# One-hot rows of four chunks from one broadcast comparison, in the three edge aggregations of a graph network kernel

## The chip, the cores and the metric

The kernel runs on one core of a Trainium2 chip. The core has TensorE (PE, matrix products into PSUM), VectorE (DVE), ScalarE (ACT), GpSimd (POOL) and SyncE (SP), which run side by side and meet at semaphores; transfers go through 16 DMA engines. The metric is the device time of one execution in microseconds (us); lower is better.

## The reference

Two rounds over 3125 nodes with 256 features and 50000 edges sorted by `dst`. Each round adds a graph step, a linear attention and a block of experts to `x`. What the change touches is the sum over edges, which stands in the reference three times:

```python
neigh = jax.ops.segment_sum(vals[:, None] * x[cols], rows, num_segments=N)   # twice, in round one
msgs = h_all[edge_types, src]
messages = jax.ops.segment_sum(msgs, dst, num_segments=node_repr.shape[0])   # once, in round two
```

For every edge a row of 256 numbers is fetched by an index, and the rows with the same target are added up.

## The kernel before

The edges are sorted on the chip by the tile of 128 nodes that they end in, and cut into chunks of 128 edges, each with one target tile. There are 416 slots for chunks, 13 turns of `CH` = 32; the last of them hold padding. `IDX` has the row to fetch for every edge, `LOC` its place (0 to 127) within the target tile, `TIL` the start of that tile. Each of the three aggregations does this for slot `s` of turn `i`:

- GpSimd issues one indirect DMA (`gather`, L486 to L494) that fetches 128 rows of a table into `ring[:, s]`. It is generated by software on GpSimd and reads its indices from `idxb` in SBUF. It waits once for each 8 slots (`PART`), until VectorE has copied the indices there (`indices`, L580).
- VectorE makes a one-hot matrix 128x128 in `hot[:, s % 16]` (`onehot`, L720): `iota` compared with the column of `LOC` that belongs to the chunk. It is made `HOTS` = 16 slots ahead of its use.
- TensorE waits for the one-hot matrix, the gathered rows and a free bank, and multiplies them into PSUM (L1409). One product in fp32 is two passes.
- VectorE waits for the product and adds it to the target tile in `AGG` or `X` (L744).

All this is code in a fixed order on each engine; nothing schedules it. In the same loops other work is put beside it at fixed slots: aggregations 0 and 1 carry the attention of round one and the sorting of the edges for round two (`column`, L666: one VectorE comparison in fp16 at L674 at every odd slot, ScalarE work at L1074, L1081 and L1082, products at L1297), aggregation 2 carries the attention output of round two (L806 on VectorE). On VectorE the order within a slot is: the add, the work beside it, `column`, the one-hot matrix for 16 slots later and, every eighth slot, the next indices. The three aggregations are separated by barriers of all engines and by other stages.

Gathers and matrices are counted in semaphores: `hot_ready` goes up by one for each matrix, `gathered[s]` by 16 for each transfer, `summed` for each product and `added` for each add.

Of the kernel before, what the change touches and what calls it, by code (L numbers as in the profile page):

```python
# [16 lines left out]
P = 128  # L17
# [9 lines left out]
CH = 32  # L27
PART = 8
HOTS = 16
LOADS = 8  # L30
UNIT = CH // 2
NCH = (E + NT * (P - 1)) // P
TURNS = (NCH + CH - 1) // CH
SLOTS = TURNS * CH
# [31 lines left out]
ALU = mybir.AluOpType  # L66
ACT = mybir.ActivationFunctionType
AX = mybir.AxisListType
ds = bass.ds
# [52 lines left out]
def turns(eng):  # L122

    with eng.Fori(0, TURNS - 1) as i:
        yield i, 2
    yield TURNS - 1, 1
# [12 lines left out]
def beside(work, i, tiles_here, s):  # L139

    u = s // UNIT
    if u < tiles_here and s % UNIT in work:
        work[s % UNIT](i * 2 + u, u)


def program(nc, T, out):
    with ExitStack() as ctx:
        def sb(name, shape, dt=F32):
            return ctx.enter_context(nc.sbuf_tensor(name, shape, dt))

        def sem(name):
            return ctx.enter_context(nc.semaphore(name))
# [18 lines left out]
        LOC = [sb(f"LOC{i}", [P, SLOTS]) for i in range(2)]  # L171
# [8 lines left out]
        iota = sb("iota", [P, SLOTS])  # L180
# [6 lines left out]
        def view(arena, at, shape):  # L187
            n = 1
            for k in shape:
                n *= k  # L190
            v = arena[:, at:at + n]
            if len(shape) == 2:
                return v.rearrange("p (a b) -> p a b", b=shape[1])
            if len(shape) == 3:
                return v.rearrange("p (a b c) -> p a b c", b=shape[1], c=shape[2])
            return v
# [53 lines left out]
        ring = view(WA, 0, (CH, ROW))  # L250
        hot = view(WA, CH * ROW, (HOTS, P))

# [70 lines left out]
        idx_ready, hot_ready = sem("idx_ready"), sem("hot_ready")  # L323
# [207 lines left out]
        def _(dve):  # L531
# [48 lines left out]
            def indices(n, i, q):  # L580

                dve.tensor_copy(idxb[:, q * PART:(q + 1) * PART], IDX[n][:, ds(i * CH + q * PART, PART)]  # L582
                                ).then_inc(idx_ready, 1)
# [82 lines left out]
            def column(n, c, free, A, R, shared):  # L666


                q, r, hi, lo = (moves[n][0:EP, ds(c + EC * k, 1)] for k in range(4))
                dve.wait_ge(perm_used, free)  # L670
                if not shared:
                    dve.tensor_scalar(A[0:EP, 0:P], iota16[0:EP, 0:P], q, hi, ALU.is_equal, ALU.mult)
                    dve.tensor_scalar(A[0:EP, P:2 * P], iota16[0:EP, 0:P], q, lo, ALU.is_equal, ALU.mult)
                dve.tensor_scalar(R[0:EP, :], iota16[0:EP, :], r, None, ALU.is_equal).then_inc(perm_ready, 1)  # L674
# [17 lines left out]
            with dve.Fori(0, EC // (COLS * ROUNDS)) as i:  # L692
                for m in range(COLS * ROUNDS):
                    c, s = i * (COLS * ROUNDS), m % COLS
# [22 lines left out]
            barrier()  # L717


            def onehot(n, i, s):  # L720

                dve.tensor_scalar(hot[:, s % HOTS, :], iota[:, 0:P], LOC[n][:, ds(i * CH + s, 1)], None, ALU.is_equal  # L722
                                  ).then_inc(hot_ready, 1)

            def aggregate(layer, dst, stride, cols, banks, work, after=None):
                n, parts = (0 if layer < 2 else 1), CH // PART
                if layer:
                    for q in range(parts):
                        indices(n, 0, q)
                for s in range(HOTS):  # L730
                    onehot(n, 0, s)
                for i, here in turns(dve):
                    for s in range(CH):
                        at = i * CH + (SLOTS * layer + s)
                        if s % LOADS == 0:
                            _, starts = nc.values_load_multi_w_load_instructions(
                                TIL[n][0:1, ds(i * CH + s, LOADS)], engines=[mybir.EngineType.DVE], min_val=0, max_val=NT * stride,
                                skip_runtime_bounds_check_because="the sort writes the starts of its tiles, of which there are NT + 1")
                        dve.wait_ge(summed, at + 1)
                        dve.wait_ge(added, at + PSB)  # L740
                        if after and s % UNIT == after[0] + 1 and s // UNIT < here:
                            dve.wait_ge(after[1], i * 2 + (s // UNIT + READY))
                        a = dst[:, ds(starts[s % LOADS], cols)]
                        dve.tensor_tensor(a, a, bank[banks[s % len(banks)]][:, 0:cols], ALU.add).then_inc(added, 1)  # L744
                        beside(work, i, here, s)
                        if layer < 2 and s % 2 and not (layer == 1 and here == 1):

                            c = i * CPT + (C0 * layer + s // 2)
                            column(1, c, c + (EC + COLS - HCOLS + 1), permA1[s // 2 % HCOLS], permR1[s // 2 % HCOLS], True)
                        if s + HOTS < CH:  # L750
                            onehot(n, i, s + HOTS)
                        elif here == 2:
                            onehot(n, i + 1, s + HOTS - CH)
                        if s % PART == PART - 1 and here == 2:
                            indices(n, i + 1, s // PART)

# [80 lines left out]

            st.link(dve.memset(AGG[:, :], 0.0))
            aggregate(0, AGG, DS, DS, [0, 1], {6: kv_bias, 9: k_feature})
            dve.wait_ge(S["kv_done"], 1)  # L840
            for h in range(2):
# [10 lines left out]
            barrier()  # L852
            barrier()
            aggregate(1, AGG, DS, D, [0, 1], {3: q_bias, 5: q_feature, 9: q_normalise, 14: q_out})
            moved(1, bank[6], bank[7])
            barrier()
# [25 lines left out]
            for g, T_, next_T in groups(dve):  # L882
                st.turn(g, 5)
                dve.wait_ge(S["ffn_gate_products"], g + 1)
                n = T_ * NE
# [68 lines left out]
            barrier()  # L954

            aggregate(2, X, D, D, [0, 1, 4, 5], {6: x_plus}, (6, S["attn1_added"]))
            dve.wait_ge(added, 3 * SLOTS + PSB)
            all_moments()
# [78 lines left out]
            for c, s, before, _, _ in chunks(dve):  # L1037
                at, span = (0, 1) if isinstance(c, int) and c == 0 else (c - 1, 2)
# [241 lines left out]
        def _(pe):  # L1280
# [11 lines left out]
            def column(c, b, A, R, shared):  # L1292
                pe.wait_ge(perm_ready, c + 1)
                if shared is not None:
                    pe.wait_ge(place_ready, shared + len(away))
                for k in range(2):
                    mm = pe.matmul(bank[b + k][:, 0:SLOTS], A[0:EP, k * P:(k + 1) * P], R[0:EP, :], start=False, stop=False)  # L1297
                mm.then_inc(perm_used, 1)
# [15 lines left out]
            for n in range(2):  # L1314
                starts(n, EP, NT, SLOTS)
                if n == 0:
# [3 lines left out]
                    with pe.Fori(0, EC // (COLS * ROUNDS)) as i:  # L1320
                        for m in range(COLS * ROUNDS):
                            u, s = divmod(m, COLS)
# [79 lines left out]
            def aggregate(layer, cols, banks, work):  # L1402
                for i, here in turns(pe):
                    for s in range(CH):
                        at = i * CH + (SLOTS * layer + s)
                        pe.wait_ge(hot_ready, at + 1)
                        pe.wait_ge(gathered[s], i * 16 + (TURNS * layer + 1) * 16)
                        pe.wait_ge(added, at + (1 + PSB - len(banks)))
                        pe.matmul(bank[banks[s % len(banks)]][:, 0:cols], hot[:, s % HOTS, :], ring[:, s, 0:cols],  # L1409
                                  start=True, stop=True).then_inc(summed, 1)  # L1410
                        beside(work, i, here, s)
                        if layer < 2 and s % 2 and not (layer == 1 and here == 1):

                            if s > 1:
                                m = s // 2 - 1
                                column(i * CPT + (EC + C0 * layer + m), 6, permA1[m % HCOLS], permR1[m % HCOLS],
                                       i * CPT + (EC // COLS * len(SHARED) + C0 * layer + m + 1))
                            if s == CH - 1:
                                m = s // 2
                                column(i * CPT + (EC + C0 * layer + m), 6, permA1[m % HCOLS], permR1[m % HCOLS],  # L1420
                                       i * CPT + (EC // COLS * len(SHARED) + C0 * layer + m + 1))
# [23 lines left out]
            for h in range(2):  # L1445
                pe.matmul(bank[4 + h][:, 0:D + 2], zeros[:, 0:P], zeros[:, 0:D + 2], start=True, stop=False)
            aggregate(0, DS, [0, 1], {1: kv_T, 4: kv_products, 12: kv_sums})
            for h in range(2):
                mm = pe.matmul(bank[4 + h][:, 0:D + 2], zeros[:, 0:P], zeros[:, 0:D + 2], start=False, stop=True)
# [180 lines left out]
            for c, s, _, b, uses in chunks(pe):  # L1630
                at, span = (0, 1) if isinstance(c, int) and c == 0 else (c - 1, 2)
# [46 lines left out]
```

## Time and profile before

| | us |
|---|---|
| median of 3 runs | 3398.29 |
| lowest, highest | 3396.81, 3398.45 |
| the profiled execution | 3397.45 |
| its span in the trace | 3395.7 |
| busy in the span: PE, DVE, POOL, ACT | 2751.1, 1762.2, 1350.6, 1167.9 |

Aggregation 0 runs from 371 to 879 us of the span, aggregation 1 from 978 to 1514, aggregation 2 from 2485 to 3020. The rest is sorting, dense layers and experts.

How to read the views. A page of the profile has groups of instructions by line, engine and tile: busy time, the mean of one in ns, then the idle time of the engine just ahead of them and what ended it. The view of one line lists durations and what its engine waited for. The timeline has one row for an instruction: start, duration, engine, line, what it writes and reads, and in brackets the idle time of its engine ahead of it. Instructions of one kind in a row are merged into one row with their number behind the x. Records of VectorE instructions in a row overlap by nearly 0.1 us. "Issue" is idle time in which the engine waited for nothing that the trace shows. Where an engine waits for several semaphores at once, the trace names the one that came last by its own records, which can be the wrong one.

### The profile page before, as it was taken

Reading aid. Unit: us, or ns where it says so; the run is one execution under the profiler, and the core shown is the slowest. Engines: PE = TensorE matmul, PEld = TensorE weight load, DVE = VectorE, ACT = ScalarE, POOL = GpSimd, SP = SyncE. Lnnn points to the kernel's source line nnn. Section 1 sums busy time; section 2 is a strip of 40 time slices with the busy share of each in tenths; the row PEclk is TensorE's granted clock in tenths of the full one; section 3 lists DMA queues with packets and bytes.
Section 4 is the critical chain, followed back from the end, with each engine's and each line's share of the span. In section 5 each row is a group of like instructions: output and inputs, shape, how many; then the busy total and the mean of one; then the engine's idle time right before and its main releaser. Section 6 shows DMA issues by size and latency. Waiting matters only on the chain. (4 is left out here: it accounts for less than half of the span.)

```text
span 3395.7 us, 50393 instructions
## 1 busy us (share of the span) xinstructions
PE 2751.1 (81%) x9903; PEld 1544.2 (45%) x9904; DVE 1762.2 (52%) x5676; ACT 1167.9 (34%) x2690; POOL 1350.6 (40%) x1374
## 2 busy tenths in 40 slices
PE   0894587777868878879999999899968777766997
PEld 0221344444544444446555556544434433345554
DVE  7999876666347666743122222333345555545322
ACT  1893465555335555522333332332300000011221
POOL 0003377777137777750000000000057777731554
PEclk9997799999889999989999999999977777757999
DMA  3001133333223333352000000022223333364332
GB/s 121 0 0 47 51 105 106 106 105 105 29 85 105 103 104 104 103 110 91 0 0 0 0 0 0 22 90 91 94 78 104 105 104 105 104 145 137 52 53 38
DMA packets 133672, 246.42 MB, mean 73 GB/s; under 512 B 25472, under 2 KB 88315, under 8 KB 133371
## 3 DMA queue, kind: packets, MB, share of 16 engines
q0 software_dynamic: 70656, 178.26, 20.6%
q1 hardware_dynamic: 62971, 67.64, 6.0%
q8 instruction: 17, 0.28, 0.0%
q14 instruction: 28, 0.23, 0.0%
HBM read 200.72 MB, written 46.02 MB: 73 GB/s over the span
## 5 line engine op out<-in xcount | busy, mean ns | idle before, releaser
L1409 PE MATMUL bank<-WA 128*128 128x256 f32 (+1 forms) x2496 | 924.8, 464 | 331.5 <-issue 119.7
L492 POOL DMA_INDIRECT WA<-table,idxb x832 | 801.2, 963 | 700.2 <-DVE idxb L582 449.3
L492 POOL DMA_INDIRECT WA<-hall,idxb x416 | 396.9, 954 | 1107.7 <-DVE idxb L582 981.2
L1409 PEld LDWEIGHTS bank<-WA 128*128 128x128 f32 x2496 | 441.3, 213 | 765.3 <-DVE WA L722 423.4
L744 DVE TENSOR_TENSOR AGG<-AGG,bank 128x258 f32 (+1 forms) x832 | 350.0, 421 | 330.9 <-PE bank L1409 321.4
L1297 PE MATMUL bank<-RA 125*128 125x416 f16 x1600 | 393.8, 345 | 47.0 <-DVE RA L674 34.8
L722 DVE TENSOR_SCALAR WA<-iota,LOC 128x128 f32<-128x128 f32 x1248 | 383.9, 311 | 0.3
L744 DVE TENSOR_TENSOR X<-X,bank 128x256 f32 x416 | 174.9, 421 | 255.4 <-PE bank L1409 248.3
L1197 ACT ACTIVATE RA<-bank,sc 128x512 f32<-128x512 f32 (+1 forms) x224 | 163.7, 732 | 363.8 <-PE bank L1485 239.3
L1081 ACT ACTIVATE RA<-RA,WA,IDX 125x128 f16<-125x128 f16 x400 | 197.2, 493 | 216.0 <-PE bank L1297 145.4
L870 DVE SCALAR_TENSOR_TENSOR X<-bank,RA,X 128x256 f32 (+1 forms) x200 | 83.5, 477 | 355.7 <-PE bank L1503 355.7
L1297 PEld LDWEIGHTS bank<-RA 125*128 125x128 f16 x1600 | 125.3, 98 | 253.2 <-DVE RA L674 116.9
L1082 ACT ACTIVATE RA<-RA,WA,LOC 125x128 f16<-125x128 f16 x400 | 191.3, 478 | 0.0
L1503 PE MATMUL bank<-WA,RA 128*128 128x256 f32 x800 | 182.5, 380 | 6.7 <-DVE X L870 6.7
L1331 PE MATMUL bank<-ident,RA 128*128 128x128 f32 x836 | 162.3, 300 | 26.4 <-ACT RA L1252 12.8
L1485 PE MATMUL bank<-RA,WA 128*128 128x512 f32 (+1 forms) x448 | 183.0, 554 | 0.1
L1494 PE MATMUL bank<-RA,WA 128*128 128x512 f32 (+1 forms) x448 | 181.8, 548 | 0.0
L1562 PE MATMUL bank<-WA,RA 128*128 128x512 f32 x400 | 179.7, 592 | 0.0
L1503 PEld LDWEIGHTS bank<-WA,RA 128*128 128x128 f32 x800 | 150.9, 190 | 46.3 <-issue 23.0
L1150 ACT COPY RA<-bank 128x256 f32<-128x256 f32 x25 | 9.3, 372 | 471.1 <-PE bank L1331 471.1
L1331 PEld LDWEIGHTS bank<-ident,RA 128*128 128x128 f32 x836 | 114.7, 157 | 115.7 <-issue 85.6
L1074 ACT ACTIVATE RA<-iota,WA 125x128 f16<-125x128 f16 x400 | 155.9, 390 | 0.0
(301 smaller groups left out, 3277.1 us busy)
## 6 DMA issues: line engine op xcount, KB each, us to landing
hall<-RA SPq DMA_DIRECT2D x24, 1024.0 KB, 4.4
WA<-table,idxb POOLq DMA_INDIRECT x832, 2.8
WA<-in_L_ffn_W SPq DMA_DIRECT2D x16, 512.0 KB
WA<-hall,idxb POOLq DMA_INDIRECT x416, 2.8
table<-XN SPq DMA_DIRECT2D x2, 3200.0 KB, 13.3
WA<-in_L_ffn_W SPq DMA_DIRECT2D x16, 256.0 KB
table<-XN SPq DMA_DIRECT2D x1, 3250.0 KB, 11.4
X<-in_x SPq DMA_DIRECT2D x1, 3072.0 KB
```

Source lines behind the costliest of these rows:

```text
L492: pool.indirect_dma_start(out=ring[:, s, 0:cols], out_offset=None, in_=table, in_offset=bass.IndirectOffsetOnAxis(ap=idxb[:, s:s + 1], axis=0)
L722: dve.tensor_scalar(hot[:, s % HOTS, :], iota[:, 0:P], LOC[n][:, ds(i * CH + s, 1)], None, ALU.is_equal).then_inc(hot_ready, 1)
L744: dve.tensor_tensor(a, a, bank[banks[s % len(banks)]][:, 0:cols], ALU.add).then_inc(added, 1)
L1081: act.activation(A[0:EP, 0:P], y[0:EP, :], ACT.Relu, bias=hi, scale=minus[n][0][0:EP, ds(c, 1)])
L1082: act.activation(A[0:EP, P:2 * P], y[0:EP, :], ACT.Relu, bias=lo, scale=minus[n][1][0:EP, ds(c, 1)]).then_inc(place_ready, 1)
L1297: mm = pe.matmul(bank[b + k][:, 0:SLOTS], A[0:EP, k * P:(k + 1) * P], R[0:EP, :], start=False, stop=False)
L1331: mm = pe.transpose(dst[:, k * P:(k + 1) * P], src[:, k * P:(k + 1) * P], ident[:, :])
L1409: pe.matmul(bank[banks[s % len(banks)]][:, 0:cols], hot[:, s % HOTS, :], ring[:, s, 0:cols], start=True, stop=True).then_inc(summed, 1)
L1485: mm = pe.matmul(bank[2 + m][:, 0:W], w1[:, e, k, m * P:(m + 1) * P], xg[:, k, 0:W], start=(k == 0), stop=(k == 1))
L1494: mm = pe.matmul(bank[m][:, 0:W], w2[:, e, k, m * P:(m + 1) * P], h1[e % 2][:, k, 0:W], start=(k == 0), stop=(k == 1))
L1503: mm = pe.matmul(bank[4 + j // 2][:, (j % 2) * D:(j % 2 + 1) * D], h2[e % 2][:, k, j * P:(j + 1) * P], wo[:, e, k, :], start=(k == 0), sto ...
L1562: mm = pe.matmul(bank[2 + q][:, :], xT[s][:, k, :], wr[:, k, q * 512:(q + 1) * 512], start=(k == 0), stop=(k == 1))
```

## The change

A new constant `HB` = 4. VectorE makes the matrices of four slots in one instruction: `iota` and four columns of `LOC`, each read through a broadcast (a stride of zero), are compared into `hot[:, s % 16 : s % 16 + 4]`. It is a `tensor_tensor` of 512 elements per partition with both inputs in SBUF, where before there were four `tensor_scalar` of 128 elements. It is issued after the add of slots 3, 7, 11 and so on, for the four slots 16 ahead of these four. `hot_ready` goes up once for four slots, and TensorE waits for it at each fourth slot.

```diff
--- before.py
+++ after.py
@@ -27,6 +27,7 @@
 CH = 32
 PART = 8
 HOTS = 16
+HB = 4
 LOADS = 8
 UNIT = CH // 2
 NCH = (E + NT * (P - 1)) // P
@@ -717,9 +718,10 @@
             barrier()
 
 
-            def onehot(n, i, s):
-
-                dve.tensor_scalar(hot[:, s % HOTS, :], iota[:, 0:P], LOC[n][:, ds(i * CH + s, 1)], None, ALU.is_equal
+            def onehots(n, i, s):
+
+                dve.tensor_tensor(hot[:, s % HOTS:s % HOTS + HB, :], iota[:, 0:P].unsqueeze(1).to_broadcast([P, HB, P]),
+                                  LOC[n][:, ds(i * CH + s, HB)].unsqueeze(2).to_broadcast([P, HB, P]), ALU.is_equal
                                   ).then_inc(hot_ready, 1)
 
             def aggregate(layer, dst, stride, cols, banks, work, after=None):
@@ -727,8 +729,8 @@
                 if layer:
                     for q in range(parts):
                         indices(n, 0, q)
-                for s in range(HOTS):
-                    onehot(n, 0, s)
+                for s in range(0, HOTS, HB):
+                    onehots(n, 0, s)
                 for i, here in turns(dve):
                     for s in range(CH):
                         at = i * CH + (SLOTS * layer + s)
@@ -747,10 +749,12 @@
 
                             c = i * CPT + (C0 * layer + s // 2)
                             column(1, c, c + (EC + COLS - HCOLS + 1), permA1[s // 2 % HCOLS], permR1[s // 2 % HCOLS], True)
-                        if s + HOTS < CH:
-                            onehot(n, i, s + HOTS)
-                        elif here == 2:
-                            onehot(n, i + 1, s + HOTS - CH)
+                        if s % HB == HB - 1:
+                            first = s - (HB - 1) + HOTS
+                            if first < CH:
+                                onehots(n, i, first)
+                            elif here == 2:
+                                onehots(n, i + 1, first - CH)
                         if s % PART == PART - 1 and here == 2:
                             indices(n, i + 1, s // PART)
 
@@ -1403,7 +1407,8 @@
                 for i, here in turns(pe):
                     for s in range(CH):
                         at = i * CH + (SLOTS * layer + s)
-                        pe.wait_ge(hot_ready, at + 1)
+                        if s % HB == 0:
+                            pe.wait_ge(hot_ready, i * (CH // HB) + (SLOTS * layer + s) // HB + 1)
                         pe.wait_ge(gathered[s], i * 16 + (TURNS * layer + 1) * 16)
                         pe.wait_ge(added, at + (1 + PSB - len(banks)))
                         pe.matmul(bank[banks[s % len(banks)]][:, 0:cols], hot[:, s % HOTS, :], ring[:, s, 0:cols],
```

VectorE in the loop of aggregation 2, around slots 2 and 3 (`bank4` and `bank5` have their products). Before:

```order
L740 REGISTER_ALU [waits summed]
L744 ISA [waits added]
L744 TENSOR_TENSOR X<-X,bank4 128x256
L722 ISA
L722 TENSOR_SCALAR WA<-iota,LOC1 128x128
L740 REGISTER_ALU [waits summed]
L744 ISA [waits added]
L744 TENSOR_TENSOR X<-X,bank5 128x256
L722 ISA
L722 TENSOR_SCALAR WA<-iota,LOC1 128x128
```

The same place of the changed kernel:

```order
L742 REGISTER_ALU [waits summed]
L746 ISA [waits added]
L746 TENSOR_TENSOR X<-X,bank4 128x256
L742 REGISTER_ALU [waits summed]
L746 ISA [waits added]
L746 TENSOR_TENSOR X<-X,bank5 128x256
L723 ISA
L723 TENSOR_TENSOR WA<-iota,LOC1 128x512
```

The comparison of slot 2 is gone, and the one behind the add of slot 3 is four times as wide and of another kind.

TensorE in the last turn of aggregation 2, slots 24 to 28. Before:

```order
L1409 MATMUL bank0<-WA 128x256 [waits added,gathered24,hot_ready]
L1409 MATMUL bank1<-WA 128x256 [waits added,gathered25,hot_ready]
L1409 MATMUL bank4<-WA 128x256 [waits added,gathered26,hot_ready]
L1409 MATMUL bank5<-WA 128x256 [waits added,gathered27,hot_ready]
L1409 MATMUL bank0<-WA 128x256 [waits added,gathered28,hot_ready]
```

The same of the changed kernel:

```order
L1414 MATMUL bank0<-WA 128x256 [waits added,gathered24,hot_ready]
L1414 MATMUL bank1<-WA 128x256 [waits added,gathered25]
L1414 MATMUL bank4<-WA 128x256 [waits added,gathered26]
L1414 MATMUL bank5<-WA 128x256 [waits added,gathered27]
L1414 MATMUL bank0<-WA 128x256 [waits added,gathered28,hot_ready]
```

Three of four waits for `hot_ready` are gone; the products and their other waits stand where they stood.

## Rows read from the trace of the kernel before

**Rows 1.** The page's costliest groups: the one-hot comparisons.

```profile
L722 DVE TENSOR_SCALAR WA<-iota,LOC 128x128 f32<-128x128 f32 x1248 | 383.9, 311 | 0.3
```

**Rows 2.** View of line L1409, TensorE's products: idle until (us, times).

```profile
  DVE WA L722: 541.4, 698
...
  DMA WA<-table,idxb: 70.8, 68
```

**Rows 3.** View of line L492, the gathers: GpSimd idle until (us, times).

```profile
  DVE idxb L582: 1430.6, 10
  issue: 377.3, 1238
```

**Rows 4.** Timeline of GpSimd: first gather after aggregation 0's stall; aggregation 2's ends.

```profile
385.08 0.95 POOL L492 DMA_INDIRECT WA<-table,idxb  x1 [43.77 <-DVE idxb L582]
...
2486.21 1.01 POOL L492 DMA_INDIRECT WA<-hall,idxb  x1 [981.21 <-DVE idxb L582]
...
3008.63 0.95 POOL L492 DMA_INDIRECT WA<-hall,idxb  x1 [0.30 <-issue]
```

**Rows 5.** Windows: length, busy PE, PEld, DVE, ACT, POOL; clock, DMA share, GB/s.

```profile
3005.00:3010.00 5.00, 3.02 (x7) 1.24 (x6) 1.26 (x3) 0.00 (x0) 3.67 (x4) 0.50 0.99 76
```

**Rows 6.** Timeline: two-input VectorE instructions ahead of a gather.

```profile
318.04 1.05 DVE L633 TENSOR_TENSOR_SCAN AGG<-WA,small,zeros 125x400 f32<-125x400 f32 x1
318.40 1.45 POOL L492 DMA_INDIRECT WA<-table,idxb  x1 [0.30 <-issue]
...
724.72 0.43 DVE L770 SCALAR_TENSOR_TENSOR RA<-RA 128x256 f32<-128x256 f32 x1
724.80 1.17 POOL L492 DMA_INDIRECT WA<-table,idxb  x1 [0.30 <-issue]
```

**Rows 7.** Timeline: a VectorE instruction that starts just behind a gather.

```profile
2700.20 0.95 POOL L492 DMA_INDIRECT WA<-hall,idxb  x1 [0.30 <-issue]
2700.22 0.28 DVE L722 TENSOR_SCALAR WA<-iota,LOC 128x128 f32<-128x128 f32 x1
```

**Rows 8.** Groups by shape: comparisons of two broadcast inputs, 640 and 280 elements.

```profile
L1012 DVE TENSOR_TENSOR RA<-iota,RA 128x640 f32<-128x640 f32 x10 | 8.2, 819 | 0.5 <-PE bank L1609 0.5
...
L1014 DVE TENSOR_TENSOR RA<-iota,RA 128x280 f32<-128x280 f32 x10 | 4.4, 442 | 0.0
```

**Rows 9.** Timeline: the 16 comparisons that open aggregation 0.

```profile
370.59 3.23 DVE L722 TENSOR_SCALAR WA<-iota,LOC 128x128 f32<-128x128 f32 x16
```

**Rows 10.** Timeline, aggregation 0: first and last fourth comparison close ahead of a gather.

```profile
387.49 0.28 DVE L722 TENSOR_SCALAR WA<-iota,LOC 128x128 f32<-128x128 f32 x1
387.60 0.99 POOL L492 DMA_INDIRECT WA<-table,idxb  x1 [0.30 <-issue]
...
843.43 0.28 DVE L722 TENSOR_SCALAR WA<-iota,LOC 128x128 f32<-128x128 f32 x1
843.56 0.97 POOL L492 DMA_INDIRECT WA<-table,idxb  x1 [0.30 <-issue]
```

**Rows 11.** The same of aggregation 1.

```profile
1008.27 0.28 DVE L722 TENSOR_SCALAR WA<-iota,LOC 128x128 f32<-128x128 f32 x1
1008.45 0.96 POOL L492 DMA_INDIRECT WA<-table,idxb  x1 [0.30 <-issue]
...
1474.94 0.28 DVE L722 TENSOR_SCALAR WA<-iota,LOC 128x128 f32<-128x128 f32 x1
1475.04 1.00 POOL L492 DMA_INDIRECT WA<-table,idxb  x1 [0.30 <-issue]
```

**Rows 12.** The same of aggregation 2.

```profile
2499.68 0.28 DVE L722 TENSOR_SCALAR WA<-iota,LOC 128x128 f32<-128x128 f32 x1
2500.10 0.95 POOL L492 DMA_INDIRECT WA<-hall,idxb  x1 [0.30 <-issue]
...
2993.06 0.28 DVE L722 TENSOR_SCALAR WA<-iota,LOC 128x128 f32<-128x128 f32 x1
2993.54 0.95 POOL L492 DMA_INDIRECT WA<-hall,idxb  x1 [0.30 <-issue]
```

## The prediction

> **What bounds the kernel now.** I read the groups of the page first, then the views of the two lines that feed the aggregations, then the timeline of GpSimd against VectorE. The one-hot comparisons take 384 us of VectorE in 1248 instructions [rows 1]. The view of the products says that TensorE sat idle 541 us until such a comparison came, and only 71 us until gathered rows came [rows 2]. That is the reading to be careful with: a comparison is made 16 slots ahead of its product, so it can't be what came last; the same product waits for its gathered rows, and those are the likelier releaser.
>
> The view of the gathers settles it. GpSimd waited for VectorE's indices 10 times in all, at the starts of aggregations for the most part, and 1238 times it went from one gather to the next with 377.3 / 1238 = 0.305 us of issue between [rows 3]. In aggregation 2 the first of 416 gathers starts at 2486.21 and the last at 3008.63 [rows 4]: (3008.63 - 2486.21) / 415 = 1.259 us each, which is 0.954 us of the instruction and 0.305 us of issue. GpSimd never rests there, so the aggregations go at its pace, about 1.26 us a slot, and TensorE and VectorE follow. In aggregation 0 the ring is full at the start, and GpSimd stands still until 385.08, when the indices for the second turn come; from then on it is the pace there too. Only the last dozen slots, padding, are set by something else: with the DMA engines at 0.99 and 76 GB/s [rows 5], the rows land later than GpSimd issues them. No comparison is made in the second half of the last turn, so this stretch covers nothing of what follows.
>
> **What is removed and added on VectorE.** 1248 comparisons go. In a row of 16 they take 3.23 us [rows 9], 0.20 us each once the overlap of the records is taken off. 312 broadcast comparisons come. The same kind of instruction, an equality of two broadcast SBUF inputs, takes 819 ns for 640 elements and 442 ns for 280 [rows 8], or 1.047 ns an element; for 512 that is 819 - 128 x 1.047 = 685 ns, call it 0.69 us, and 0.61 us in a row. VectorE is relieved of 1248 x 0.20 - 312 x 0.61 = 59 us. All of it lies beside the gathers: TensorE, VectorE and their waits have time to spare within 1.26 us a slot, and the indices are written some twenty slots before GpSimd needs them. So the relief is worth nothing, except in the opening of aggregation 0, where 16 comparisons stand ahead of the first add and GpSimd waits for the indices behind it: 3.2 us become 4 x 0.61 + 0.08 = 2.5, a gain of 0.7 us, if TensorE, whose first product now waits for a comparison of 0.69 us, isn't later by as much (bounds 0 and 0.7; I take -0.7). The waits that TensorE drops, 936 of them, had long been satisfied: nothing. An add or a column that comes while the long comparison runs is up to 0.4 us later, and TensorE with it; the cover is the slack in the slot and the indices' lead, and without it each would cost up to that 0.4.
>
> **What the new instruction does to GpSimd.** This is the term that decides. A gather of 0.95 us is longer when a VectorE instruction with two SBUF inputs is already running as it starts. A scan of 1.05 us that started at 318.04 ended at 319.09; the gather that started at 318.40 took 1.45 us, 0.50 more [rows 6]. A 0.43 us instruction on two SBUF tensors started at 724.72 and ended at 725.15; the gather of 724.80 took 1.17, 0.22 more [rows 6]. In both the gather loses what is left of the VectorE instruction at its start, 0.69 and 0.35 us, less 0.19 and 0.13. It looks as if the gather wants to read its indices 0.13 to 0.19 us in, and has to wait for the end. An instruction that starts 0.02 us behind the gather's start doesn't hurt it [rows 7], and over the three aggregations none that started later than 0.08 us ahead of the gather did. The price of one comparison of 0.69 us that starts x ahead of the next gather is then 0.69 - x - 0.16 for x from 0.08 to 0.53 us, and nothing otherwise: at most 0.45.
>
> Where does it start? It stands behind the add of each fourth slot, as the old comparison of that slot did, and the add follows the gather's landing; a gather that is late shifts its own landing and all behind it, so the phase should stay as it is. I took the fourth comparisons of each loop, 100 in each aggregation, and x from the next gather's start. Aggregation 0: 31 within the window, the first with x = 0.11, the last with 0.13 [rows 10], mean price 0.28: 8.7 us. Aggregation 1: 17, the first 0.18, the last 0.10 [rows 11], mean 0.35: 5.9 us. Aggregation 2: 53, the first 0.42, the last 0.48 [rows 12], mean 0.117: 6.2 us. Together 20.8 us. With 0.19 in place of 0.16 it is 17.7, with 0.13 it is 24.3. If the phases came out even instead, 0.45 / 1.26 of 312 instructions would pay 0.225 each: 25 us.
>
> Against this, the old short comparisons cost a little too, where they started close ahead of a gather: 0.99, 0.97 and 1.00 us in place of 0.95 in three of these rows [rows 10, 11]. There are 57 such cases at about 0.03: -1.7 us. At the openings of aggregations 1 and 2 GpSimd starts into the row of comparisons; now the first gather of aggregation 2 loses 0.06, 1.01 us [rows 4], with long ones at most 0.45 for each of two gathers. I take +0.3 each, +0.6.
>
> The Trainium skill has a rule that speaks against the main term. Its page SBUF — State Buffer, section Who interferes with whom, says that a VectorE instruction with two SBUF inputs holds only the read side of the port pair shared with GpSimd, and infers that generating descriptors needs the write side, which is held by the two-port modes, the old `tensor_scalar` among them. By that inference the change would free GpSimd rather than hold it, and the sum would be the second rival's; the trace disagrees, with 0.50 and 0.22 us lost behind two-input instructions, presumably since an indirect gather also reads its indices.
>
> **The sum.** 20.8 - 1.7 - 0.7 + 0.6 = +19.0 us. On the profiled execution's 3397.45 us (span 3395.7) that is 3416.5; it lay 0.8 us below the median of the runs, so I say 3417. By the two bounds for the release and even phases: 3413 to 3422; with phases that move, 3408 to 3428.
>
> **The rivals.** First, VectorE really is what TensorE waits for, as rows 2 say literally. Then the relief of 59 us would come off the end: about 3339. For it: the 541 us. Against it: the lead of 16 slots and GpSimd's unbroken row. It decides as soon as GpSimd shows waits for indices in the middle of an aggregation. 4 in 100, with anything else that ends over 0.2% below.
>
> Second, the comparison doesn't hold the gathers: a plain `tensor_tensor` behaves otherwise than the scan, or the lighter VectorE lets it start outside the window. What is left is -1.7 - 0.7, or 3395. For it: it is a phase effect, and in aggregations 0 and 1 over two thirds of the fourth comparisons miss the window now. Against it: two kinds of two-input instruction obey one law. With hits under 9 us counted here, 19 in 100.
>
> Third, the phases draw into the window, so that every comparison is paid at the mean of 0.225: 312 x 0.225 = 70 us, less 1.8 for the rest: 3466. For it: in aggregation 2 half of them are in it. Against it: the shift should leave the phase alone. 6 in 100.
>
> **How the numbers follow.** The forecast has 71 in 100, 3417 with its own range of 3408 to 3428. A measurement can tell about 0.2%, 6.8 us, from no change, so the second rival is no change. Slower 0.71 + 0.06 = 0.77, the same 0.19, faster 0.04. The range for 8 in 10 reaches down to 3394, to take in the second rival, and up to 3440 for phases worse than counted.
>
> **What would show it.** The comparison at 0.68 to 0.70 us, 312 of them, and VectorE's busy time for them 215 us for 384. The mean gather in aggregation 2 at 0.954 + 6.2 / 416 = 0.969 us, with single ones up to 1.4, and these only where a comparison started 0.08 us or more ahead. The row of gathers longer by 6 to 9 us in each aggregation, the stages between unchanged. If gathers stay at 0.954, the law is wrong for this instruction; if GpSimd has new waits for indices, the pace has gone over to VectorE or TensorE, and the whole sum with it.

## The result

| | median us | lowest to highest |
|---|---|---|
| before | 3397.55 | 3396.14 to 3398.45 |
| changed | 3430.26 | 3429.02 to 3431.17 |

The changed kernel is slower: the ratio is 1.0097, with a 95% interval of 1.0085 to 1.011, or 32.7 us. Its profiled execution took 3429.02 us, its span is 3427.3.

The groups of the page of the changed kernel (line numbers are one to four higher than before; columns as in [rows 1]):

```profile
L493 POOL DMA_INDIRECT WA<-table,idxb x832 | 824.2, 991 | 699.2 <-DVE idxb L583 449.6
L493 POOL DMA_INDIRECT WA<-hall,idxb x416 | 408.2, 981 | 1108.8 <-DVE idxb L583 984.8
L723 DVE TENSOR_TENSOR WA<-iota,LOC 128x512 f32<-128x512 f32 x312 | 212.9, 685 | 0.0
```

The comparisons did what they were made for: 212.9 us of VectorE where there were 383.9 [rows 1], at 685 ns each. But the gathers, 0.95 us each before [rows 4], now take 0.981 us in the mean in aggregation 2 and 0.991 in the other two. The view of the gathers says that GpSimd is as busy without a break as before, only slower:

```profile
  DVE idxb L583: 1434.3, 22
  issue: 373.7, 1226
```

Against [rows 3] twelve of its pauses have changed their name from issue to indices, but the idle time on indices grew by 3.7 us, 0.31 each: it is the ordinary pause between two gathers with another label, not a new wait.

Where the time went can be read from the first and the last gather of each aggregation (in aggregation 0 the 33rd and the last):

| us | aggregation 0 | 1 | 2 |
|---|---|---|---|
| before | 483.7 | 524.9 | 522.4 |
| changed | 491.2 | 540.3 | 533.7 |
| difference | +7.6 | +15.5 | +11.3 |

That is +34.3 us. The stall of GpSimd in aggregation 0 (first to 33rd gather) is shorter by 1.7 us. The sum is +32.6, and the two profiled spans differ by 31.6: nothing else in the kernel has a share that can be told from the 1 to 3 us by which the other stages differ between profiled executions.

And this is how a single gather loses it. The timeline of the changed kernel, aggregation 1:

```profile
1073.83 0.69 DVE L723 TENSOR_TENSOR WA<-iota,LOC 128x512 f32<-128x512 f32 x1
1073.90 1.43 POOL L493 DMA_INDIRECT WA<-table,idxb  x1 [0.30 <-issue]
```

The comparison has 0.62 us left as the gather starts, and the gather takes 0.48 us more than 0.95. A comparison that starts only 0.03 us ahead does the same:

```profile
1329.01 0.68 DVE L723 TENSOR_TENSOR WA<-iota,LOC 128x512 f32<-128x512 f32 x1
1329.04 1.47 POOL L493 DMA_INDIRECT WA<-table,idxb  x1 [0.30 <-issue]
```

The 300 comparisons of the three loops (the other 12 open the aggregations) follow this one by one: where one starts 0.03 to 0.56 us ahead of a gather, the gather is longer by what is left of the comparison less 0.128 us, the smallest such difference being 0.124 and the largest 0.132; none of the 169 others lengthens the gather behind it by over 0.025 us. That is 31 of 100 comparisons in aggregation 0 with 8.8 us, 40 in aggregation 1 with 15.0 and 60 in aggregation 2 with 11.4: 35.2 us. The openings of aggregations 1 and 2 add 2.0, and the old short comparisons, which had held gathers a little, no longer do.

### The profile page after: what moved, and what is told of

It is laid out like the page before. It is cut to its first block and busy times, and to the rows that moved or that the text cites. A ratio compares the mean times of both kernels' runs of the same rounds, so it can differ in the third digit from the quotient of the medians.

```text
span 3427.3 us, 47969 instructions
## 1 busy us (share of the span) xinstructions
PE 2797.6 (82%) x9903; PEld 1565.2 (46%) x9904; DVE 1681.4 (49%) x4740; ACT 1167.9 (34%) x2690; POOL 1384.5 (40%) x1374
## 5 line engine op out<-in xcount | busy, mean ns | idle before, releaser
L1414 PE MATMUL bank<-WA 128*128 128x256 f32 (+1 forms) x2496 | 955.1, 479 | 319.4 <-DMA WA<-table,idxb 152.1
L493 POOL DMA_INDIRECT WA<-table,idxb x832 | 824.2, 991 | 699.2 <-DVE idxb L583 449.6
L493 POOL DMA_INDIRECT WA<-hall,idxb x416 | 408.2, 981 | 1108.8 <-DVE idxb L583 984.8
L1414 PEld LDWEIGHTS bank<-WA 128*128 128x128 f32 x2496 | 449.1, 216 | 772.4 <-issue 331.7
L723 DVE TENSOR_TENSOR WA<-iota,LOC 128x512 f32<-128x512 f32 x312 | 212.9, 685 | 0.0
## 6 DMA issues: line engine op xcount, KB each, us to landing
table<-XN SPq DMA_DIRECT2D x1, 3250.0 KB, 11.4
```

Of the source, the lines that this page charges most:

```text
L493: pool.indirect_dma_start(out=ring[:, s, 0:cols], out_offset=None, in_=table, in_offset=bass.IndirectOffsetOnAxis(ap=idxb[:, s:s + 1], axis=0)
L723: dve.tensor_tensor(hot[:, s % HOTS:s % HOTS + HB, :], iota[:, 0:P].unsqueeze(1).to_broadcast([P, HB, P]), LOC[n][:, ds(i * CH + s, HB)].u ...
```

## The experiments

Theory 1: a long VectorE instruction with two inputs in SBUF, running as a gather starts, keeps that gather from reading its indices until it ends. Theory 2: the harm is the lump, four comparisons at once, behind which adds, columns and indices are late. Theory 3: any long VectorE instruction holds a gather, whatever it reads. Each kernel was timed beside the kernel before on the same chip, and the differences below are against those runs (median of before 3394.6 us for the first four kernels, 3392.9 for the last three).

**Four short comparisons in the place of the long one.**

```diff
-                dve.tensor_tensor(hot[:, s % HOTS:s % HOTS + HB, :], ...
+                for k in range(HB):
+                    ins = dve.tensor_scalar(hot[:, s % HOTS + k, :], iota[:, 0:P], LOC[n][:, ds(i * CH + s + k, 1)], None, ALU.is_equal)
+                ins.then_inc(hot_ready, 1)
```

> The changed kernel's order, but each broadcast comparison is four tensor_scalar comparisons of 128 elements one behind the other (the old instructions, after every fourth add, hot_ready once for four). Theory 1, a single long instruction with two SBUF inputs holds the gather that starts during it: each of the four is 0.28 us and a gather can get in between, so at most 0.15 us a hit; gathers of aggregation 2 back to 0.954 to 0.957 us, time 3394 to 3398 us (before, less the 2.0 us of the shorter opening of aggregation 0 where that comes from the order). Theory 2, the delay comes from doing four comparisons in a lump (columns, adds and indices behind it late): the lump of four is 0.8 us, longer than the 0.69 of the change, so 3425 to 3435 us as changed.

3397.77 us, +3.2, ratio 1.0009 (1.0 to 1.0018). Its gathers, by shape:

```profile
L493 POOL DMA_INDIRECT WA<-table,idxb x832 | 805.7, 968 | 699.7 <-DVE idxb L583 452.2 <-issue 247.5
L493 POOL DMA_INDIRECT WA<-hall,idxb x416 | 397.8, 956 | 1106.1 <-DVE idxb L583 979.6 <-issue 126.5
```

The order of the change and a lump that is longer than its own (0.87 us for four, where the long comparison takes 0.69) cost a tenth of what the change costs, and the interval reaches down to no change. Theory 2 is out. It came out some 3 us above what theory 1 had expected. The reason is that a row of four gives four chances to start just ahead of a gather: 72, 72 and 31 gathers are longer than 0.965 us in the three aggregations, where before it was 26, 47 and 7, but each by little.

**The same long comparison, with `iota` read from PSUM.** A bank is idle in aggregation 1 (5) and in aggregation 2 (6), none in aggregation 0, which stays as changed.

```diff
+            grid = [iota[:, 0:P], bank[5][:, 0:P], bank[6][:, 0:P]]
...
-                dve.tensor_tensor(hot[:, s % HOTS:s % HOTS + HB, :], iota[:, 0:P].unsqueeze(1).to_broadcast([P, HB, P]),
+                dve.tensor_tensor(hot[:, s % HOTS:s % HOTS + HB, :], grid[layer].unsqueeze(1).to_broadcast([P, HB, P]),
...
+                if layer:
+                    st.link(dve.tensor_copy(grid[layer], iota[:, 0:P]))
```

> The changed kernel, but in aggregations 1 and 2 the broadcast comparison reads iota from an idle PSUM bank (copied there once per aggregation), so that it has one input in SBUF; aggregation 0 is as changed. Theory 1: no gather is held by a comparison any more in these two, although it is as long as before (0.68 to 0.70 us): gathers of aggregation 2 at 0.954 us, and 13.0 + 11.4 us of the change's loss and under 1 us of the openings come back: 3404 to 3407 us. Theory 3, any long VectorE instruction with an SBUF output does it: 3428 to 3432 us. The phases of the comparisons against the gathers in aggregation 1 tell besides whether the order alone moved them (36 of 100 inside the window again) or the held gathers did (about 17 of 100 as before).

3398.23 us, +3.6, ratio 1.001 (1.0001 to 1.0019). The groups by shape, comparison and gathers:

```profile
L493 POOL DMA_INDIRECT WA<-hall,idxb x416 | 396.2, 953 | 1106.9 <-DVE idxb L583 980.7 <-issue 126.2
L725 DVE TENSOR_TENSOR WA<-bank,LOC 128x512 f32<-128x512 f32 x208 | 141.6, 683 | 0.1
```

The comparison is as long as it was, 683 ns, and 54 of the 100 in aggregation 2 start within the window ahead of a gather, but no gather there takes more than 0.965 us. Theory 3 is out, theory 1 stands. The time is below the 3404 to 3407 us expected: the kernel before was itself 2.9 us faster in this series, and the expectation left out what the old comparisons had cost, 2.5 us in these two aggregations (below). From first to last gather, aggregation 1 takes 523.0 us and aggregation 2 521.8, both less than before; aggregation 0, still with two inputs in SBUF, 489.8.

**Two columns at a time, and eight.** Only the constant differs.

```diff
-HB = 4
+HB = 2
```

> HB = 2: 624 broadcast comparisons of 256 elements, two SBUF inputs. Theory 1: each 0.42 us, so a gather is held only where one starts 0.08 to 0.29 us ahead of it, by 0.42 - x - 0.125, 0.22 at most and 0.11 in the mean; at even phases 624 x 0.21 / 1.26 x 0.11 = 11 us, so 3397.5 + 11 - 1.7 - 1 = 3406 us, 3400 to 3412 with the phases open. Theory 2 (a lump of two): a third of the way from one to four, 3408 us, with no gather lengthened.

3404.16 us, +9.6, ratio 1.0026 (1.0016 to 1.0037): within the 3400 to 3412 expected, and gathers are lengthened, so theory 2 fails here too.

```diff
-HB = 4
+HB = 8
```

> HB = 8: 156 broadcast comparisons of 1024 elements. Theory 1: 685 + 512 x 1.047 ns = 1.22 us each, nearly a gather's period, so held where one starts 0.08 to 1.10 us ahead, 0.51 us in the mean and 1.0 at most; at even phases 156 x 1.02 / 1.26 x 0.51 = 64 us, so 3397.5 + 64 - 4 = 3458 us, 3435 to 3480 with the phases open. If instead VectorE's total time is what counts, it falls again (156 x 1.14 = 178 us for 190) and the time is 3425 to 3430 us.

3475.64 us, +81.0, ratio 1.0237 (1.0223 to 1.0251). The comparisons and the gathers of aggregation 2 with two columns, then with eight, by shape:

```profile
L493 POOL DMA_INDIRECT WA<-hall,idxb x416 | 402.1, 966 | 1106.5 <-DVE idxb L583 980.3 <-issue 126.1
L723 DVE TENSOR_TENSOR WA<-iota,LOC 128x256 f32<-128x256 f32 x624 | 259.2, 418 | 0.0
```

```profile
L493 POOL DMA_INDIRECT WA<-hall,idxb x416 | 422.5, 1016 | 1107.8 <-DVE idxb L583 981.3 <-issue 126.5
L723 DVE TENSOR_TENSOR WA<-iota,LOC 128x1024 f32<-128x1024 f32 x156 | 189.7, 1218 | 0.1
```

VectorE has the least to do with eight columns (189.7 us), and the kernel is slowest. One case in the timeline of eight:

```profile
2691.49 1.22 DVE L723 TENSOR_TENSOR WA<-iota,LOC 128x1024 f32<-128x1024 f32 x1
2691.83 1.71 POOL L493 DMA_INDIRECT WA<-hall,idxb  x1 [0.30 <-issue]
```

0.88 us were left and the gather took 0.76 more. Over all held gathers of the loops, the rest less the loss is 0.126 to 0.128 us in the mean with two, four and eight columns alike. With two columns, 97 of 600 are paid (13.1 us in all), with eight 145 of 150 (82.6 us; even phases had given 64). In the kernel with two columns the first gather of aggregation 2 was held besides by the opening row of eight comparisons: it took 2.91 us.

**Eight columns, with `iota` from PSUM** in aggregations 1 and 2, as above.

> HB = 8 with iota read from an idle PSUM bank in aggregations 1 and 2 and from SBUF in aggregation 0. Theory 1 (a long instruction with two SBUF inputs holds the gather): the comparisons are 1.22 us long as with HB = 8 from SBUF, yet no gather of aggregation 2 is over 0.97 us and the pace there is 1.257 to 1.259 us a slot; of the 81 us that HB = 8 cost over before, only aggregation 0's part stays, about 24 us: 3415 to 3422 us where before has 3395. Theory 3 (length alone): 3465 to 3476 us.

3413.86 us, +20.9, ratio 1.0061 (1.0045 to 1.0076). By shape:

```profile
L493 POOL DMA_INDIRECT WA<-hall,idxb x416 | 396.3, 953 | 1107.1 <-DVE idxb L583 985.2 <-issue 121.9
L725 DVE TENSOR_TENSOR WA<-bank,LOC 128x1024 f32<-128x1024 f32 x104 | 126.5, 1218 | 0.1
```

A comparison of 1.218 us, almost a gather's period, and not one gather of aggregation 2 above 0.96. From first to last gather aggregation 0 takes 508.4 us, +24.7 against before; the other two 522.7 and 521.8, as with four columns. The length costs nothing once one input has left SBUF.

**The comparisons of before in aggregation 0, four columns from PSUM in the other two.**

```diff
-HB = 4
+HB = (1, 4, 4)
...
+                if layer == 0:
+                    dve.tensor_scalar(hot[:, s % HOTS, :], iota[:, 0:P], LOC[n][:, ds(i * CH + s, 1)], None, ALU.is_equal
+                                      ).then_inc(hot_ready, 1)
+                    return
```

> Aggregation 0 exactly as in the kernel before (one tensor_scalar per slot); aggregations 1 and 2 with one broadcast comparison for four slots, iota read from PSUM. Theory 1: aggregation 0 as before (483.7 us from its 33rd to its last gather), aggregation 1 523.0 us and aggregation 2 521.8 us between first and last gather where before has 524.9 and 522.4: 2 to 3 us below before, about the smallest difference that can be told. If VectorE's relief had a worth of its own, more than that.

3390.47 us, -2.5, ratio 0.9994 (0.9985 to 1.0003). Nominally the fastest of all, and the 2 to 3 us that were expected, but the interval includes no change. The aggregations: 483.4, 522.8 and 521.8 us.

**One comparison per slot, from PSUM**: the order of before, aggregation 0 as before. `HB = (1, 1, 1)` in the kernel above.

> One comparison per slot in the order of the kernel before; in aggregations 1 and 2 it is a tensor_tensor with iota from PSUM, about 0.28 us, so it holds no gather. This measures the term for what the old comparisons cost the gathers by themselves (1.7 us in all): aggregation 1 shorter by 0.5 to 1.3 us, aggregation 2 by 0.3, the time the same as before within 2 us. It tells too which part of the phases in aggregation 1 belongs to the order of VectorE: with the old order about 17 of the 100 fourth comparisons should start 0.08 to 0.53 us ahead of a gather, with the order of the change 30.

3391.70 us, -1.2, ratio 0.9996 (0.9987 to 1.0005). The aggregations: 483.4, 523.0 and 521.8 us. So the old short comparisons, `tensor_scalar` with `iota` and the column of `LOC` both in SBUF, had cost aggregations 1 and 2 1.9 and 0.6 us by themselves, more than the 0.5 to 1.3 and 0.3 expected. This is read from the spans, which agree within 0.4 us in the four kernels that read `iota` from PSUM; the difference in the time itself can't be told from none.

The two last kernels also answer what moved the phases. Of the 100 fourth comparisons of aggregation 1, so many start 0.07 to 0.53 us ahead of a gather (about the window of the forecast), and so many 0.03 to 0.56 us (the window in which the long comparison held every gather):

| | order on VectorE | gathers held | 0.07 to 0.53 | 0.03 to 0.56 |
|---|---|---|---|---|
| before | old | hardly | 17 | 24 |
| one per slot from PSUM | old | no | 18 | 28 |
| four from PSUM in 1 and 2 | new | no | 31 | 34 |
| the same, 0 as before | new | no | 37 | 38 |
| the change | new | yes | 38 | 40 |

It is the order. With the comparison of the slot before gone, VectorE comes to that of slots 15 and 31 about 0.15 us sooner. Before, these began within 0.06 us of the start of a gather in 22 of 25 cases, 11 times just ahead of it and 11 times just behind; in the new order they begin 0.09 to 0.25 us ahead of it in 24 of 25 (the last but one row) and 0.05 to 0.30 us in 22 of 25 (the change). The held gathers themselves shift nothing, since all that follows a gather shifts with it.

## Why the prediction was right, and where it was off

The forecast was 3417 us, +19.5 on the median; measured were 3430, +32.7, within the range and of the sign that was forecast, by the mechanism that was forecast, but outside the forecast's own 3408 to 3428. Step by step:

- **The bound**, that the aggregations go at GpSimd's pace and not at that of VectorE, as a literal reading of [rows 2] would have it: right. With eight columns VectorE works least and the kernel is slowest. In the changed kernel the same view names the comparison for 12.2 us only, where it had 541.4, though a comparison is now made 13 to 16 slots ahead of its product and was made 16 ahead before.
- **The length of the comparison**, 685 ns from [rows 8]: right, 685.
- **The law of the price** from the two cases in [rows 6]: right in form. The constant was mis-sized: I took 0.16 between 0.13 and 0.19; all comparisons of four kernels give 0.13, and at the phases of before that makes the 20.8 us 23.7. The 0.19 came from a scan: all 23 scans that were running as a gather started, over the nine traces, give 0.185 to 0.196, so it is a constant of the scan's own and says nothing of a comparison. Why it differs is not shown.
- **The window's near edge** at 0.08 us: wrong, and by a little the largest part of the miss (6.1 us). I wrote that no comparison that started later than 0.08 us ahead had held a gather. The trace of before has ten that did, from 0.058 us on:

```profile
1191.33 0.28 DVE L722 TENSOR_SCALAR WA<-iota,LOC 128x128 f32<-128x128 f32 x1
1191.39 1.05 POOL L492 DMA_INDIRECT WA<-table,idxb  x1 [0.30 <-issue]
```

  Of the short comparisons that started 0.03 to 0.09 us ahead, 12 held the gather and 39 did not; the long ones held it each time from 0.03 us on. With this edge the phases of before give 11.6, 9.9 and 8.2 us, 29.8 in place of 23.7.
- **The phases stay as they are**: wrong too. I argued only that a late gather shifts its followers with it, which held, and forgot that three comparisons of four were being taken out of VectorE's order. Against those 11.6, 9.9 and 8.2 us, 8.8, 15.0 and 11.4 were measured: 5.4 us more in all, most of it in aggregation 1, where the comparisons of slots 15 and 31 had stood around the start of a gather and came to stand ahead of it. In aggregation 0 the new phases saved 2.8 us; the forecast had foreseen neither sign.
- **The openings of aggregations 1 and 2**: I took +0.6 us with 0.45 as the most for one gather. It was +2.0. The first gather of aggregation 1 in the changed kernel:

```profile
985.12 2.50 DVE L723 TENSOR_TENSOR WA<-iota,LOC 128x512 f32<-128x512 f32 x4
985.77 2.67 POOL L493 DMA_INDIRECT WA<-table,idxb  x1 [110.56 <-DVE idxb L583]
```

  The comparisons end at 987.62, the gather took 1.7 us more than 0.95: it waited for the row, not for one of its members. In aggregation 2 the same row held the first gather at 1.43 us only, where 1.01 stood in [rows 4], so a gather does get in between two of them at times. With `iota` from PSUM, the same place:

```profile
984.03 2.48 DVE L725 TENSOR_TENSOR WA<-bank,LOC 128x512 f32<-128x512 f32 x4
984.35 0.95 POOL L493 DMA_INDIRECT WA<-table,idxb  x1 [110.74 <-DVE idxb L583]
```

- **The old comparisons' own cost**, -1.7 us in all: -2.5 us in aggregations 1 and 2 alone, by the spans with the comparison from PSUM in the old order. Somewhat too small.
- **VectorE's relief is worth nothing but -0.7 us at the opening of aggregation 0**: the stall there is shorter by 1.7 us. The opening row is 0.7 us shorter, as forecast, but the kernel with four short comparisons, whose row is as long as ever, has 1.6 of the 1.7. What the forecast left out is TensorE's clock. From 376 to 380 us of the span it was at its lower level, 1.2 GHz, before and at its upper one, 2.4 GHz, in the changed kernel (length, busy PE, PEld, DVE, ACT, POOL, then the clock; before first):

```profile
376.00:380.00 4.00, 4.00 (x8) 2.17 (x7) 1.92 (x7) 2.03 (x5) 0.00 (x0) 0.50 0.02 6
```

```profile
376.00:380.00 4.00, 4.00 (x16) 2.40 (x15) 2.06 (x7) 2.05 (x5) 0.00 (x0) 1.00 0.02 4
```

  The granted clock rose from 0.50 to 1.00 at 380.0 us before and at 376.0 in the changed kernel. Four products 512 wide that stand ahead of the add of slot 5 took 3.04 us before and 1.88 here, 1.2 us less. The other kernels agree: with the old order in aggregation 0 the clock rose at 379.6 and 380.2 us, with the new one, four short comparisons included, at 374.9 to 376.3. This is the one place where GpSimd waits for VectorE and TensorE, so it shows in the time. What in the new order brings the clock up sooner wasn't tried.

The Trainium skill's inference (SBUF — State Buffer, Who interferes with whom) that `tensor_tensor` leaves descriptor generation alone, since that needs only the write side, does not carry over to an indirect gather as a whole: 131 gathers in the loops of the changed kernel were held by one. For the later part of a gather the traces agree with it: the 112 comparisons of the changed kernel that started 0.45 to 0.72 us behind the start of a gather took 0.68 to 0.69 us like all others, where the old `tensor_scalar` in that place took 0.40 us in the mean and up to 0.52, for 0.28 elsewhere. The same section's plain rule, that an instruction with two SBUF inputs contends with a GpSimd instruction that reads SBUF and one with at most one such input doesn't outside the two-port modes, agrees with every run here, down to the 0.95 us gathers beside comparisons of 1.218 us from PSUM.

## What to carry to other kernels

Where GpSimd issues gathers without a break and sets the pace, judge a VectorE instruction by what it reads and how long it runs, not by VectorE's total: here 171 us less of VectorE's busy time went with 33 us more of the kernel's. Fusing short instructions into one long one with two SBUF inputs widens the window in which it can catch a gather and raises the price of each catch, so the cost grows faster than the length (+10, +33, +81 us for two, four, eight columns); one input moved to an idle PSUM bank takes it all away. And when an estimate rests on where two engines' instructions meet to within 0.1 us, taking anything out of the order of one of them is enough to move it: count the phases again for the new order, or take even phases as the middle of the estimate and leave room on both sides. With the edge of 0.03 us and the 0.128 us measured here, even phases would give some 16, 33 and 67 us for two, four and eight columns in the loops (an estimate); measured were 13.1, 35.2 and 82.6.

## What the runs showed of the hardware

- A gather of 128 rows, issued by software, took 0.95 us and 0.305 us of issue to the next. It could bear about 0.13 us of a running comparison of two SBUF inputs, for comparisons of 0.42, 0.685 and 1.22 us alike; that it reads its indices at that point is the reading that fits, not something the traces show.
- The edge is sharp for the long comparisons: over the kernels with two, four and eight columns, each one that started 0.03 us or more ahead of a gather and had more than 0.15 us left held it, and none that started less than 0.02 us ahead did; between the two, one of eight did. A comparison that starts behind the gather held nothing.
- What is read counts, and two wide SBUF inputs are not the only case. Over the nine traces, of the VectorE instructions that had run for 0.1 us and had 0.2 us left as a gather started, the two-input comparisons held it 363 times of 363, and the `tensor_scalar` in fp16 of `column` 57 of 57 by the same 0.13 us; the comparisons with `iota` in PSUM held it 0 times of 262, and the adds of a PSUM bank to `AGG` or `X` 0 of 984.
- A row of four two-input comparisons held a gather for 1.7 us at one place and for 0.5 at another, a row of eight short ones for 2.0. What decides whether it gets in between two of them wasn't tried.
- TensorE's granted clock rose from 0.50 to 1.00 some 4 us sooner at the opening of aggregation 0 in each of the kernels with the new order there, which was worth 1.2 us in four products.
